# The rough score maxima of the next head pair, spread over all slots of a pair

**Trace summary.** One profiled execution on the slowest core, in us unless ns is written; L12 is line 12 of the kernel. 1 busy time (PEld: TensorE's weight loads), 2 busy tenths in 40 slices (PEclk: granted clock), 3 DMA queues, 4 the chain that ended last, 5 costly groups with the idle time before them and its releaser, 6 DMA issues.

```text
span 1451.4 us, 23125 instructions
## 1 busy us (share of the span) xinstructions
PE 1238.4 (85%) x7016; PEld 595.8 (41%) x7021; DVE 822.9 (57%) x1769; ACT 836.3 (58%) x1293; POOL 802.5 (55%) x604
## 2 busy tenths in 40 slices
PE   2987779699999879999998978999999998678810
PEld 2543446344445523333333632333333334566610
DVE  4555546765553765555541676566766642565544
ACT  2654544277664427676676435777777776356521
POOL 0072333666663537777776363777777777035453
PEclk9998999799999969999999977999999999799965
DMA  8000000000000000000000000000000000156753
GB/s 278 1 1 1 0 15 30 0 2 0 0 0 15 30 1 1 1 0 0 0 0 15 30 22 12 23 23 22 11 11 22 22 22 15 51 131 189 183 137 95
DMA packets 42935, 51.19 MB, mean 35 GB/s; under 512 B 5824, under 2 KB 39872, under 8 KB 42432
## 3 DMA queue, kind: packets, MB, share of 16 engines
q1 hardware_dynamic: 36816, 37.37, 8.1%
q0 software_dynamic: 4864, 10.51, 3.4%
q10 hardware_dynamic: 1200, 2.62, 0.6%
HBM read 35.65 MB, written 14.83 MB: 35 GB/s over the span
## 4 chain that ended last, share of the span: by engine, by line
PE 64%; DVE 12%; issue 8%; POOL 6%; ACT 6%; DMA 3%; another core or an unknown queue 1%; DVEq 0%; SPq 0%; ACTq 0%; POOLq 0%
PE ps L1345 22%; PE ps L1361 17%; PE ps L1317 8%; POOL D L389 3%; PE ps L1180 2%; PE ps L1446 2%; PE ps L1182 2%; DVE mxp L838 2%; PE ps L1181 2%; ACT B L531 1%; DMA B<-in_L_attn_x 1%; POOL C L398 1%; ACT C L460 1%; PE ps L1331 1%; PE ps L1430 1%
## 5 line engine op out<-in xcount | busy, mean ns | idle before, releaser
L389 POOL TENSOR_TENSOR D<-D,B 128x1024 f32<-128x1024 f32 (+3 forms) x256 | 510.7, 1995 | 121.7 <-ACT B L531 111.1
L838 DVE TENSOR_REDUCE mxp<-ps 128x1 f32<-128x512 f32 (+3 forms) x640 | 384.9, 609 | 272.9 <-PE ps L1317 195.4
L531 ACT ACTIVATE B<-ps 128x1024 f32<-128x1024 f32 (+1 forms) x320 | 285.9, 893 | 212.4 <-PE ps L1345 131.2
L1345 PE MATMUL ps<-A,KTh 128*128 (+4 forms) x1280 | 343.4, 352 | 16.9 <-ACT ps L460 16.9
L460 ACT ACTIVATE ps<-D 128x1024 f32<-128x1024 f32 (+1 forms) x320 | 287.7, 900 | 103.1 <-DVE D L851 66.8
L1361 PE MATMUL ps<-B,kv 128*64 128x512 f32 (+3 forms) x1280 | 302.5, 553 | 4.7 <-ACT C L460 3.4
L1317 PE MATMUL ps<-KTh,A 128*128 128x512 f16 (+3 forms) x640 | 237.3, 377 | 17.5 <-DVE mxp L838 14.3
L1345 PE MATMUL ps<-A,KTl 128*128 (+4 forms) x640 | 224.0, 350 | 0.0
L382 POOL TENSOR_TENSOR D<-B 128x1024 f32<-128x1024 f32 (+1 forms) x32 | 71.1, 2221 | 194.2 <-ACT B L531 194.2
L1345 PEld LDWEIGHTS ps<-A,KTh 128*128 128x128 f16 x1280 | 104.1, 98 | 174.5 <-issue 106.3
L398 POOL TENSOR_TENSOR C<-C,c 128x128 f32<-128x128 f32 x128 | 63.1, 512 | 169.2 <-ACT C L460 169.2
(11 more groups left out here) (203 smaller groups left out, 1576.5 us busy)
## 6 DMA issues: line engine op xcount, KB each, us to landing
results<-B SPq DMA_DIRECT2D x64, 128.0 KB
B<-in_L_attn_x SPq DMA_DIRECT2D x8, 512.0 KB, 4.1
xnTl<-in_L_ffn_experts_gate_up SPq DMA_DIRECT2D x16, 256.0 KB, 2.8
A<-in_L_attn_wq SPq DMA_DIRECT2D x1, 3072.0 KB, 26.4
D<-in_L_attn_wo SPq DMA_DIRECT2D x1, 2048.0 KB, 31.5
xn_rows<-B SPq DMA_DIRECT2D x4, 512.0 KB, 3.0
x_rows<-B SPq DMA_DIRECT2D x4, 512.0 KB, 4.1
xnTl<-in_L_ffn_experts_down SPq DMA_DIRECT2D x16, 128.0 KB, 2.5
```

Of the source, the lines that this page charges most:

```text
L389: nc.gpsimd.tensor_tensor(acc[:, :, c0:], acc[:, :, c0:], Pr[:, kt % P_RING, :, c0:], ALU.add).then_inc(sum_done, 1)
L531: nc.scalar.activation(Pr[:, kt % P_RING, :, c0:], ps[:, 2 * (kt % ST_RING):2 * (kt % ST_RING) + 2, c0:], ACT.Exp, scale=SM_SCALE).then_in ...
L838: V.tensor_reduce(mxp[:, s, i4, kc:kc + 1], ps[:, BK_X + j % MX_RING, 0:w], AX.X, ALU.max).then_inc(mx_free, 1)
L1345: ins = T.matmul(ps[:, bk, c0:], k[:, keys], v[:, q], start=False, stop=True, skip_group_check=True)
```

**Old kernel.**

| quantity | value |
|---|---|
| median of 3 runs | 1452.22 us (1448.84 to 1453.64) |
| profiled execution, own time | 1453.2 us |
| its span in the profile | 1451.4 us |
| TensorE busy | 1238.4 us, 85% |
| VectorE busy | 822.9 us, 57% |
| ScalarE busy | 836.3 us, 58% |
| GpSimd busy | 802.5 us, 55% |
| mean granted TensorE clock | 0.938 of full speed |

**Reference program.**

```python
def attention(x, ...):                       # after a layer norm
    q_nope, q_pe = ...                       # 16 heads, 128 + 64 wide
    ckv, k_pe = ...                          # 64-wide latent, one for all heads
    kv = (ckv @ wkv_b) ...
    scores = jnp.einsum('bhqd,bhkd->bhqk', qs, ks_) * scale
    scores = jnp.where(causal, scores, jnp.finfo(scores.dtype).min)
    attn = jax.nn.softmax(scores, axis=-1)
    out = jnp.einsum('bhqk,bhkd->bhqd', attn, v)
    ...
    return out @ wo
```

**Modification.** Unit `j` no longer stands in slot `j`. The units are spread over the slots, at most one to a slot, up to slot 3 KT - 6, and the two slots of the spreads follow the last unit of each head. With KT = 4 the slots are the same as before. With KT = 8, 12 and 16 the two spreads move from slots 11 and 18, 15 and 26, 19 and 34 to slots 13 and 21, 19 and 33, 25 and 45. TensorE and VectorE both follow the new order.

```diff
+        def units_by(slot, qc):
+
+            return min(slot * units(qc) // max(units(qc), 3 * tiles_of(qc) - 5), units(qc))
+
+        def slot_of(j, qc):
+
+            return min(slot for slot in range(3 * tiles_of(qc)) if units_by(slot + 1, qc) > j)
+
         def spread_slots(qc):
 
-            return units(qc) // 2 + 3, units(qc) + 2
+            U = units(qc)
+            return slot_of(U // 2 - 1, qc) + 4, slot_of(U - 1, qc) + 3
...
-                        if ahead and slot < U:
-                            maxima(qc, p + 1, slot)
+                        if ahead:
+                            for j in range(units_by(slot, qc), units_by(slot + 1, qc)):
+                                maxima(qc, p + 1, j)
...
-                        if ahead and slot < U:
-                            max_unit(p + 1, slot)
+                        if ahead:
+                            for j in range(units_by(slot, qc), units_by(slot + 1, qc)):
+                                max_unit(p + 1, j)
```

**Estimate beforehand.** The prediction took TensorE to bound the attention stages and summed 1452 + 22 (chain) + 10 (last chunk's cut) + 2 (earlier cut) - 5 (front slots) = 1481 us, range 1461 to 1497 us.

**Outcome.** Slower: a run takes 2.8% more time than it did.

The changed kernel takes 1494.86 us (median of 9 runs, 1485.43 to 1496.18), the one before 1452.93 us (10 runs): ratio 1.0278, 95% interval 1.0249 to 1.0307, about 42 us slower. The profiled execution of the changed kernel took 1487.2 us and has a span of 1485.4 us. Part of its distance to the median may lie in its end, which is short: from the last chunk's softmax sums on (1227.1 us before, 1267.0 us after) it needed 218.4 us where the one before needed 224.3 us. Up to that point the two traces differ by 39.9 us.

A forecast was written before the change was run, and what follows sets the result against it.

The forecast's parts named there:

- TensorE is the bound, with little to hand back: Attention stages: TensorE, busy 99.69 and 99.79 of 100 us, bounds them, so thinner first slots can hand back little.
- The chain at a pair's end: Spread, copy and seed, 2.4 us, against 1.35 us of TensorE work: about 1.05 us wait at 21 pair ends, +22 us.
- The last chunk's weight cut ahead of the last reduction: Last chunk: VectorE's cut behind slot 41 delays the last mrow and spread, 1.5 us more in 7 pairs, +10 us.
- Front slots hand back 5 us: First slots of a pair: thinned maxima give back 0.2 to 0.3 us a pair over 21 pairs, about 5 us.
- the earlier cut costs 2 us: Pairs with weight cuts: the earlier cut stalls some units by perhaps 0.3 us a pair, +2 us.
- The way to the other side: Remaining TensorE work covers the short chain and freed front slots give 0.4 us in each of 21 pairs: 1444 us.

**Why the forecast of 1481 us had the right cause and was 14 us short.**

The main cause of the measured slowdown (1452.93 to 1494.86 us) is the late slot of the last spread. The spread on TensorE, VectorE's copy into `minus_m` and the seed, by which ScalarE puts that shift into the score bank, stand in series ahead of the next head pair's first score matmul. From the last key tile's slot TensorE has less work left than they take, so it idles up to 1.12 us at 21 pair ends. With the late slots for the spreads alone, and all maxima where they were, the kernel took 1480.63 us and the pairs 1.18 to 1.19 us more: 24.9 us. With evenly spread maxima that end three slots earlier (in the second chunk this is the old order) it took 1459.23 us, and that wait was gone.

- **TensorE is the bound, with little to hand back.** Right as to the bound: of two stretches of 100 us in which it was busy for 99.69 and 99.79 us, it is now busy for 95.67 and 93.08 us, and the waits that came in show in the pair times. (The second stretch now holds a part of the chunk's start too.)
- **The chain at a pair's end, forecast as 2.4 us against 1.35 us of remaining work, 1.05 us a pair, 22 us.** Right. The trace has 2.53 us from the spread's start to the next pair's first score matmul. Counted from start to start the work in between takes 1.34 us (0.22 for the spread, 0.32 for the scores, 0.80 for the values step), which leaves 1.19 us; the pairs grew by 1.18 to 1.19 us, 24.9 us in all.
- **The last chunk's weight cut ahead of the last reduction, forecast as 1.5 us more a pair, 10 us.** The mechanism was right and the term too large. Reduction, cut, reduction and `mrow` were forecast to take 3.9 us up to the spread and took 2.92 us (1082.80 to 1085.72 us): the cut took 1.45 us and not 1.91 us, and the steps followed each other without the gaps that were allowed for. TensorE waited 0.58 us for `mrow`. With the cut behind the last copy the pairs took 45.00 in place of 45.75 us: 0.75 us a pair, 5.2 us.
- **Front slots hand back 5 us, the earlier cut costs 2 us, together -3 us.** Here the step that failed is the gain in the front: the two came out at +8.4 us. What is left of the pair times once the late spreads and the second cut are taken out is 0.32, 0.21 and 0.67 us a pair in the second, third and fourth chunk (1.51 - 1.19, 1.40 - 1.19, 2.60 - 1.18 - 0.75), and 7 x 1.20 = 8.4 us. TensorE had almost no idle time that thinner front slots could free: between its rows 0 us a pair in the second chunk and 0.11 us in the other two. They brought it sooner to the first values step of a pair, whose bank ScalarE has still to copy out, and there it now waits 0.32, 0.32 and 0.37 us. That is the whole surplus of the second chunk (0.32) and of the third (0.32 - 0.11 = 0.21), and 0.26 us of the fourth, 5.5 us in all. With only the spreads late this wait was 0, 0.10 and 0.11 us, and with the units ending three slots earlier it was 0 us in the second chunk, where the order was the old one, and 0.32 and 0.38 us in the others; so the even spreading makes it. The fourth chunk's first cut makes one of the maxima's matmuls wait 0.22 us, 1.5 us in seven pairs, so that term was about right. The last 0.19 us a pair of the fourth chunk is no wait in TensorE's rows; its cause stays open.
- **The way to the other side**, in which the remaining work covers the chain and the front gives 0.4 us a pair, did not occur in either half.

Sum: 24.9 + 5.2 + 8.4 = 38.5 us in the pairs, against 41.9 us between the medians; the pair periods do not cover the other 3.4 us, and their cause stays open. The forecast had 29 us: 2.9 us too little for the chain, 4.8 us too much for the second cut, and 11.4 us too little for the front with the first cut. The errors of the second cut and of the front have opposite signs; that the total came no further off is luck.

The Trainium skill (Perfetto Trace Analysis, Optimization Strategy) says that a gap that repeats regularly on the engine that should be saturated can mean too few buffers for the next tile. Here the repeated gap of 1.12 us had another reason: it went away with the same buffers, when its producers were issued three slots earlier. That section's other advice, to find what the gap waits for and let those dependencies start sooner, is what this case's runs bear out.

**What to carry to other kernels.**

Work that prepares the next round of a loop has a deadline that is the length of its chain over all engines before the round ends, here 2.5 us. Spreading it evenly over a saturated engine won nothing on that engine here and gave the slack before the deadline away. Look at what follows the last item, not at how even the items are: ending three slots earlier took the kernel from 1494.86 to 1459.23 us, most of it by the deadline and about 5 us by the weight cut that then stood behind the last item. A long operation placed among short ones on a two-bank ring can cost wherever it stands in their midst: VectorE's second cut made TensorE wait 0.58 us in one place and 0.48 us one key tile earlier, and none behind the last copy. It need not cost much: with the maxima ending three slots earlier, TensorE waited 0.03 us behind the first cut, which still stood among them. So an operation that nobody waits for soon is best put behind the last item.

**What the runs showed of the hardware that was not expected.**

The same cut of 128x768 on VectorE took 0.95 us when GpSimd was idle (put behind the last copy), and 3.11 us before the change, when a GpSimd addition had started just ahead of it (1002.37 to 1004.72 us; the cut ended at 1005.54 us, 0.82 us after it). With the change it took 1.45 us and ended 0.82 us after the GpSimd addition that was under way (1082.23 to 1084.04 us; 1084.86 us). The six traces of this case hold 96 such cuts. In 87 of them a GpSimd addition was under way at the start, and each of these cuts ended 0.81 or 0.82 us after that addition. So the length of such a cut is the rest of GpSimd's instruction plus about 0.8 us, which is why the forecast took it too long from a row of before. The other nine took 0.95 us. Two of them started 0.1 us ahead of a GpSimd addition, and then the addition was the longer one: 3.06 us at 916.07 us before the change, where the addition of the same form just before it had taken 2.35 us. GpSimd around the cut of before:

```profile
1002.37 2.35 POOL L389 TENSOR_TENSOR D<-D,B 128x1024 f32<-128x1024 f32 x1 [0.70 <-ACT B L531]
```

The Trainium skill (SBUF — State Buffer, Who interferes with whom) says that a VectorE instruction with two SBUF inputs contends with a GpSimd instruction that reads SBUF, that the shared port pair is an exclusive lock, and that the order of issue decides who is blocked. The cuts agree with it in both orders.
